# Cross attention in two layers: V made in 128-token products, emptied by two engines, its bias moved to the output's

## The chip, the cores and the metric

The kernel runs on one core of one Trainium2 chip. The time is the device time of one execution in microseconds (us). The core has five engines that take their instructions from queues of their own: TensorE (PE, with its weight loads shown apart as PEld), VectorE (DVE), ScalarE (ACT), GpSimd (POOL) and SyncE (SP), which issues all DMA transfers here. They wait for one another by semaphores only. SBUF is the on-chip memory of 128 partitions; PSUM is the memory into which TensorE writes its products.

## The reference, cut to what matters

There are 16 batches of x and ctx (called g in the kernel), each [128 channels, 1024 tokens]. Layer 0 is attention over channels, in both directions, and gives an x of the same shape. Layer 1 takes ctx as query, key and value, in chunks of 64 tokens and 8 heads of 16 channels:

```python
def _chunk_attn(q, k, v, masks, W_in, b_in, W_out, b_out):
    Wq, Wk, Wv = jnp.split(W_in, 3, axis=0)
    bq, bk, bv = jnp.split(b_in, 3, axis=0)
    def proj(t, W, b):
        t = t.transpose(0, 2, 1) @ W.T + b
        return t.reshape(N, nc, CHUNK, H, Dh)
    qh = proj(q, Wq, bq)
    kh = proj(k, Wk, bk)
    vh = proj(v, Wv, bv)
    scores = jnp.einsum('bnqhd,bnkhd->bnhqk', qh, kh) * scale
    scores = scores + jnp.where(km[:, :, None, None, :] > 0, 0.0, NEG)
    attn = jax.nn.softmax(scores, axis=-1)
    out = jnp.einsum('bnhqk,bnkhd->bnqhd', attn, vh).reshape(N, T, C)
    out = out @ W_out.T + b_out
    return out.transpose(0, 2, 1) * masks
out = _chunk_attn(q, k, v, masks, W_in, b_in, W_out, b_out) + x
mu = jnp.mean(out, axis=2, keepdims=True)
var = jnp.mean(jnp.square(out - mu), axis=2, keepdims=True)
return (out - mu) * jax.lax.rsqrt(var + EPS)
```

The rows of `attn` sum to 1, so the bias bv adds bv to each row of the attention's output and W_out bv to each row of the product behind it.

## The kernel before

The program is written out by hand for 16 batches with no loop on the chip. Each engine has one block, and in it a `body` that is called for the start (START), for batches 0 to 15, and for the end. Body b works on the attention of batch b, on layer 0 of batch b, on the projections of batch b+1 (the "front": products q0, q1, k0, k1, V0, V1) and on the output of batch b-1 (the "back": rb1, wo0, wo1). The digit is the half of the 1024 tokens.

TensorE goes through a batch in four stages s of 256 tokens. A stage has, in this order: the scores of stage s (`scores`, L882), the bf16 scores of stage s+1 from which a maximum is taken (`max_scores`, L868 and L872), the subtraction of the maximum by a product (`shift`, L890), then the products that the table `PLACE` (L34) lists for this stage, and last the outputs of stage s (`outputs`, L904, and the softmax's sums in `dn`, L915). Stage 1 holds A, q0, S, q1, V0; stage 2 holds QA, wo0, rb0, V1, PM; stage 3 holds y0, wo1, y1. All products of `PLACE` are written in turn to two PSUM banks, `misc0` and `misc1`. A product may start (`put`) when the one before it in its bank has been emptied (`evicted`), and the engine that empties it waits for it (`take`).

V is made with the tokens on the partitions. For each 64 tokens there are two matmuls (L837), one for the even heads into partitions 0 to 63 and one for the odd heads into 64 to 127, which is 16 matmuls for a half. VectorE empties them with two additions of the bias tile `bv` (L656), one for each 64 partitions, into `Vz`, where the channels of the other heads stay zero. In stage 2 VectorE goes on, in order: R from wo0 (L578), On by rb0 (L688), the maxima of stage 3 (L671), V1 (L656), then the weights of layer 0's last product, WYG and WYX from PM (L639), WYh (L642, a cast) and WYl (L644, a subtraction). TensorE waits for WYl before y0. POOL spreads the maxima into `mex` (L384), adds Y to R (L392) and splits fp32 operands into two parts (L282, L397).

ScalarE empties q and k with their bias (L453, L468), casts them to bf16 (L459, L474), takes the exponentials (L511), and empties PV and y. SP sends `qs` and `kb` to the spread tiles `Qz` and `Kz`, 8 transfers each.

At the start ScalarE clears `Qz0` (L441), VectorE `Vz[:, 0]` (L563), POOL `Vz[:, 1]`, `Qz1` and `Kz1` (L370 to L374). VectorE spreads the first K itself (`spread_first`, L663), then empties V0, takes the first maxima and empties V1. At the end VectorE's order is: R from wo1 of batch 14 (L578), the first half of batch 15's output, which needs the mask that SP loads behind that step (L303), the reciprocals for its second half (`recips`, L677 to L681), the sum of the first half (L586), On by rb1 (L688), the statistics of batch 14 (L599, L606), the second half, the scaling of batch 14's R (L611), the statistics of batch 15 and its scaling. POOL computes 1/sqrt in `root` (L401, L403).

## Time and profile before

| | us |
|---|---|
| median of 3 runs | 485.58 (485.23 to 485.91) |
| the profiled execution, its own time | 485.16 |
| its span, from the first instruction to the last | 483.4 |
| PE busy | 449.1 (93%) |
| DVE busy | 360.6 (75%) |
| POOL busy | 263.0 (54%) |
| ACT busy | 249.6 (52%) |

The profiled execution's time is 1.8 us more than its span. A batch takes 28.42 us in the middle of the program: the outputs of stage 1 begin at 228.74 us and, one batch later, at 257.16 us. The page's chain that ended last is PE for 66%, DVE for 17% and ACT for 7% of the span. A line's time in a group is the sum over its instructions; two neighbouring instructions of an engine can overlap in the records by some hundredths of a us, so the distance of starts tells more exactly what one costs.

### The profile page before, as it was taken

The numbers are of one execution on the slowest core, as the hardware profiler recorded it, in microseconds if no ns is written. First come the engines' busy times: TensorE is split into PE (matmuls) and PEld (weight loads), VectorE is DVE, ScalarE is ACT, GpSimd is POOL, SyncE is SP. The second block draws the span as 40 slices with busy tenths as digits, with TensorE's granted clock in tenths as the row PEclk, the third lists the DMA queues.
The fourth block names the chain that finished last, engine by engine and source line by source line (L and its number), as shares of the span: only waits on it lengthen the run. The fifth ranks groups of instructions, "written<-read, shape, count | busy, mean of one in ns | idle before, by whom it ended". The sixth has DMA issues, their size and how long they took to land.

```text
span 483.4 us, 19997 instructions
## 1 busy us (share of the span) xinstructions
PE 449.1 (93%) x8602; PEld 332.0 (69%) x8602; DVE 360.6 (75%) x640; ACT 249.6 (52%) x579; POOL 263.0 (54%) x261
## 2 busy tenths in 40 slices
PE   5799999999999999999999999999999999999972
PEld 2677767777676776767677676777777677777640
DVE  8748577867778786787878777787877778676745
ACT  6374736456373555727445473645647364564420
POOL 6526455573754657375464746546474654746331
PEclk9899999999999999999999999999999999999995
DMA  6744345463644545364454546554354555433112
GB/s 207 229 135 111 113 90 178 106 181 118 152 165 99 177 105 167 128 152 165 104 178 94 155 146 131 188 105 179 94 151 150 129 185 113 176 91 111 47 45 87
DMA packets 22839, 65.64 MB, mean 136 GB/s; under 512 B 5664, under 2 KB 6048, under 8 KB 22752
## 3 DMA queue, kind: packets, MB, share of 16 engines
q1 hardware_dynamic: 22752, 64.37, 46.3%
q8 instruction: 68, 1.11, 0.9%
q14 instruction: 19, 0.16, 0.1%
HBM read 43.64 MB, written 8.39 MB: 108 GB/s over the span
## 4 chain that ended last, share of the span: by engine, by line
PE 66%; DVE 17%; ACT 7%; issue 7%; DMA 2%; POOL 1%; DVEq 0%; POOLq 0%; ACTq 0%; SPq 0%
PE sc L882 10%; PE misc L781 7%; PE misc L791 6%; PE misc L816 6%; PE pv L904 5%; PE sc L890 5%; PE misc L783 5%; PE misc L782 5%; DVE Vz L656 4%; PE dn L915 4%; DVE nmx L671 4%; PE misc L837 3%; DVE WYh L642 3%; ACT PT L511 3%; PE misc L924 2%
## 5 line engine op out<-in xcount | busy, mean ns | idle before, releaser
L384 POOL TENSOR_TENSOR mex<-nmx,i2b 128x512 bf16<-128x512 bf16 x128 | 130.7, 1043 | 157.3 <-DVE nmx L671 157.3
L511 ACT ACTIVATE PT<-sc,nb 128x256 f32<-128x256 f32 x256 | 107.5, 477 | 154.4 <-PE sc L890 154.4
L671 DVE TENSOR_REDUCE nmx<-mx 128x8 bf16<-128x512 f32 x128 | 81.9, 680 | 6.4 <-PE mx L872 6.4
L882 PE MATMUL sc<-Qz,ks 64*64 64x128 f32 x2048 | 71.4, 277 | 2.0 <-DVE nmx L671 2.0
L882 PEld LDWEIGHTS sc<-Qz,ks 64*64 64x64 f32 x2048 | 55.8, 134 | 14.7 <-issue 12.5
L656 DVE TENSOR_TENSOR Vz<-misc,bv 64x512 f32<-64x512 f32 x64 | 43.3, 677 | 0.5
L904 PEld LDWEIGHTS pv<-PT,Vz 128*32 128x32 f32 x2048 | 31.6, 109 | 16.7 <-issue 11.7
L282 POOL TENSOR_TENSOR Gl<-G,Gh 128x512 fp32r<-128x512 f32 x30 | 37.5, 1272 | 9.4 <-DVE Gh L700 9.4
L904 PE MATMUL pv<-PT,Vz 128*32 128x64 f32 x2048 | 42.0, 222 | 0.0
L578 DVE SCALAR_TENSOR_TENSOR R<-misc,first,maskb 128x512 f32<-128x512 f32 x30 | 22.5, 751 | 25.5 <-PE misc L783 25.5
L837 PEld LDWEIGHTS misc<-first,G 128*64 128x64 f32 x1024 | 32.4, 138 | 12.2 <-DVE Ssb L626 5.5
L915 PE MATMUL dn<-PT,third 128*32 128x128 f32 x1024 | 40.1, 273 | 0.3 <-issue 0.3
L392 POOL TENSOR_TENSOR R<-R,Y 128x512 f32<-128x512 f32 x30 | 38.4, 1279 | 2.4 <-DVE R L578 2.4
L890 PE MATMUL sc<-mex,bones 128*128 128x512 bf16 x128 | 39.3, 388 | 0.3 <-POOL mex L384 0.3
L837 PE MATMUL misc<-first,G 128*64 128x64 f32 x1024 | 36.6, 225 | 3.0 <-DVE R L578 3.0
L397 POOL TENSOR_TENSOR Odl<-On,Odh 128x512 fp32r<-128x512 f32 x30 | 38.5, 1283 | 0.0
L688 DVE TENSOR_TENSOR On<-On,misc 128x512 f32<-128x512 f32 x32 | 21.9, 683 | 22.3 <-PE misc L924 22.3
L495 ACT COPY Y<-misc 128x512 f32<-128x512 f32 x32 | 18.8, 587 | 35.6 <-PE misc L816 35.6
L700 DVE CAST Gh<-G 128x1024 fp32r<-128x1024 f32 x16 | 22.8, 1428 | 16.4 <-PE misc L816 15.1
L791 PEld LDWEIGHTS misc<-GT,XT 128*128 128x128 f32 x256 | 31.3, 193 | 2.5 <-issue 0.3
L781 PE MATMUL misc<-Gh,Wh 128*128 128x512 f32 x60 | 29.6, 493 | 3.6 <-ACT qs L453 3.6
L816 PE MATMUL misc<-X,WYX 128*128 128x512 f32 x64 | 32.7, 592 | 0.0
(105 smaller groups left out, 854.4 us busy)
## 6 DMA issues: line engine op xcount, KB each, us to landing
G<-g_in SPq DMA_DIRECT2D x16, 512.0 KB, 4.0
XT<-xT_in SPq DMA_DIRECT2D x16, 512.0 KB, 3.6
GT<-gT_in SPq DMA_DIRECT2D x16, 512.0 KB, 4.6
Qz<-qs SPq DMA_DIRECT2D x128, 64.0 KB, 2.4
X<-x_in SPq DMA_DIRECT2D x16, 512.0 KB, 4.8
maskb<-mask_in SPq DMA_DIRECT2D x16, 512.0 KB, 4.4
y_out<-R SPq DMA_DIRECT2D x15, 512.0 KB, 2.7
Kz<-kb SPq DMA_DIRECT2D x120, 32.0 KB, 2.3
```

The lines of the kernel that those rows point to most:

```text
L384: nc.gpsimd.tensor_tensor(mex[:, n % 2, r], nmx[:, n % 2, r, :, None].to_broadcast([C, 2 * HR, CH]), i2b[:, None, :].to_broadcast([C, 2 * ...
L511: nc.scalar.activation(PT[:, n % 2, c].rearrange("p (r a) q -> p r (a q)", r=RG), SC[:, :, C * c:C * c + C], ACT.Exp, bias=col).then_inc(e ...
L656: ins = nc.vector.tensor_tensor(o, s, bias, ALU.add)
L671: nc.vector.tensor_reduce(nmx[:, n % 2, r, :], MX[r][:].rearrange("p (h k) -> p h k", k=CH), AX_X, ALU.max, negate=True).then_inc(mx_taken, 1)
L781: pe.matmul(dst[:], wh, th, start=True, stop=False)
L791: ins = pe.matmul(dst[:, 0:C], XT[:, C * t:C * t + C], GT[:, C * t:C * t + C], start=(t == 0), stop=(t == T // C - 1))
L816: ins = pe.matmul(dst[:], WYX[:], X[:, cols], start=False, stop=True)
L837: ins = pe.matmul(dst[CH * e:CH * e + CH, CH * t:CH * t + CH], G[:, c0:c0 + CH], WQKV[:, 2, :].rearrange("p (h e d) -> p e h d", e=2, d=D) ...
L882: pe.matmul(SC[o, r, C * c:C * c + C], ks[k, par, tokens(s, c)], slots(Qz[par][k, :, tokens(s, c)], e), start=(c == 0), stop=False, skip_g ...
L890: pe.matmul(SC[:, r], bones[:].rearrange("p c k -> p (c k)"), mex[:, n % 2, r].rearrange("p h q -> p (h q)"), start=False, stop=True, skip ...
L904: pe.matmul(PVb[32 * h:32 * h + 32, c0:c0 + CH], Vz[:, par, CQ * s + c, h].rearrange("p e d -> p (e d)"), PT[:, n % 2, c, h], start=True, ...
L915: ins = pe.matmul(DN[32 * h:32 * h + 32, 0:2 * CH], gather[:, part], PT[:, n % 2, 2 * pp:2 * pp + 2, h], start=(part == 0), stop=(part == ...
```

## The change

V's products: four matmuls (`C` = 128 tokens each, all 128 channels) in place of 16 for a half. The tokens of two chunks then lie on partitions 0 to 63 and 64 to 127. ScalarE empties the lower 64 partitions, VectorE the upper 64, each with two copies (even and odd heads) without a bias, and the bank is free when both have counted up (`OUTS`). The bias of V is multiplied by `WO` in one product of one column, `bo`, in stage 0 of body 0, and added to the output's bias. At the start the clearing is dealt out anew, and the first maxima stand before V0. At the end the statistics of batch 14 come first, POOL scales its R, and the mask's use comes behind the reciprocals. The batch index is a plain number now; that renames much and moves nothing.

```diff
-            sp.dma_start(bv[:], b_v.to_broadcast([C, C])).then_inc(bv_in, 16)
+            sp.dma_start(WO[:], wo).then_inc(wo_in, 16)
...
-            pool.memset(Vz[:, 1], 0.0).then_inc(setup_pool, 1)
+            pool.memset(Qz1[:], 0.0).then_inc(zeroed_pool, 1)
             pool.memset(halfneg[:], -0.5).then_inc(setup_pool, 1)
             pool.memset(epsc[:], EPS).then_inc(setup_pool, 1)
-            pool.memset(Qz1[:], 0.0).then_inc(zeroed_pool, 1)
-            pool.memset(Kz1[:].bitcast(F32), 0.0).then_inc(zeroed_pool, 1)
...
                     root(before(LAST))
+                    pool.wait_ge(rstd_done, B - 1)
+                    nc.gpsimd.tensor_scalar(R[:], R[:], mv[:, 0:1], rstd[:, 0:1], ALU.subtract, ALU.mult).then_inc(normed, 1)
                     root(LAST)
...
             nc.scalar.copy(Qz0[:], zero[:, :, None].to_broadcast([C, HR, T])).then_inc(zeroed_act, 1)
+            nc.scalar.copy(Kz1[:], zero[:, :, None].to_broadcast([C, HR, T])).then_inc(zeroed_act, 1)
...
+        def v_home(n, j, c, e):
+
+            return Vz[CH * e:CH * e + CH, n].rearrange("p (t c) h e d -> p c e t h d", c=2)[:, c, e, 4 * j:4 * j + 4]
+
+        def v_made(src, c, e):
+
+            return src[CH * c:CH * c + CH, :].rearrange("p (t h e d) -> p e t h d", h=HP, e=2, d=D)[:, e]
...
+            def evict_v(at, j):
+                src = take(act, at, f"V{j}")
+                past(act, pv_done, at, NQ, 0, 0)
+                if at.b() < 0:
+                    act.wait_ge(zeroed_dve, 1)
+                for e in range(2):
+                    ins = nc.scalar.copy(v_home(nxt(at), j, 0, e), v_made(src, 0, e))
+                ins.then_inc(out_sem(at, f"V{j}"), 1)
...
                     narrow_q(at, 0)
+                    evict_v(at, 0)
                     narrow_q(at, 1)
                 raw(at, 0)
                 exps(at, 2, 0)
                 layer0(at, "QA")
                 exps(at, 2, 1, 2, 3)
+                if more:
+                    evict_v(at, 1)
...
-            dve.memset(Vz[:, 0], 0.0).then_inc(zeroed_dve, 1)
+            dve.memset(Vz[:], 0.0).then_inc(zeroed_dve, 1)
...
-                    for c in range(2):
-                        rows = slice(CH * c, CH * c + CH)
-                        o = Vz[rows, n, 8 * j:8 * j + 8, :, c, :]
-                        s = src[rows, :].rearrange("p (n h d) -> p n h d", n=8, d=D)
-                        bias = bv[rows, :].rearrange("p (h e d) -> p e h d", e=2, d=D)[:, c, None].to_broadcast([CH, 8, HP, D])
-                        ins = nc.vector.tensor_tensor(o, s, bias, ALU.add)
+                    for e in range(2):
+                        ins = nc.vector.tensor_copy(v_home(n, j, 1, e), v_made(src, 1, e))
...
+                    maxima(At(0), 0)
                     front(at, "V0")
-                    maxima(At(0, 0), 0)
                     front(at, "V1")
...
+                    norm(before(LAST))
+                    recips(before(LAST), 1)
                     masked(LAST, last_R, 0)
-                    recips(before(LAST), 1)
+                    normalise(before(LAST), 1, LAST)
                     last_added(0)
-                    normalise(before(LAST), 1, LAST)
-                    norm(before(LAST))
                     masked(LAST, last_R, 1)
                     last_added(1)
-                    scale_out(before(LAST))
                     norm(LAST)
                     scale_out(LAST)
...
+                if not back:
+                    src = take(dve, at, "bo")
+                    nc.vector.tensor_tensor(bo[:], src[:, 0:1], bcol[:, 2:3], ALU.add).then_inc(out_sem(at, "bo"), 1)
...
-                    for t in range(8):
-                        c0 = HALF * int(name[1]) + CH * t
-                        for e in range(2):
-                            ins = pe.matmul(dst[CH * e:CH * e + CH, CH * t:CH * t + CH], G[:, c0:c0 + CH],
-                                            WQKV[:, 2, :].rearrange("p (h e d) -> p e h d", e=2, d=D)[:, e], start=True, stop=True)
+                    for t in range(4):
+                        c0 = HALF * int(name[1]) + C * t
+                        ins = pe.matmul(dst[:, C * t:C * t + C], G[:, c0:c0 + C], WQKV[:, 2, :], start=True, stop=True)
+                if name == "bo":
+                    pe.wait_ge(wo_in, 16)
+                    ins = pe.matmul(dst[:, 0:1], WO[:], bcol[:, 4:5], start=True, stop=True)
```

VectorE in stage 2 of a body with both front and back, before (64x32x16 is 64 partitions of 32 runs of 16 elements):

```order
L578 SCALAR_TENSOR_TENSOR R<-misc,first,maskb 128x512
L688 TENSOR_TENSOR On<-On,misc 128x512
L671 TENSOR_REDUCE nmx<-mx 128x8 x2
L656 TENSOR_TENSOR Vz<-misc,bv 64x32x16 x2
L639 TENSOR_TENSOR WYG<-misc,second 128x128
L639 TENSOR_TENSOR WYX<-misc,second 128x128
L642 CAST WYh<-WYG 128x128
L644 TENSOR_TENSOR WYl<-WYG,WYh 128x128
```

The same place after the change:

```order
L591 SCALAR_TENSOR_TENSOR R<-misc,bo,maskb 128x512
L697 TENSOR_TENSOR On<-On,misc 128x512
L680 TENSOR_REDUCE nmx<-mx 128x8 x2
L665 COPY Vz<-misc 64x4x4x16 x2
L652 TENSOR_TENSOR WYG<-misc,second 128x128
L652 TENSOR_TENSOR WYX<-misc,second 128x128
L655 CAST WYh<-WYG 128x128
L657 TENSOR_TENSOR WYl<-WYG,WYh 128x128
```

The order is the same; the two instructions for V have half the elements (4x4x16, 256 a partition) and read no bias.

VectorE at the end of the program, before, from R of batch 14's second half (`G` holds batch 15's output):

```order
L578 SCALAR_TENSOR_TENSOR R<-misc,first,maskb 128x512
L578 SCALAR_TENSOR_TENSOR G<-misc,first,maskb 128x512
L677 RECIPROCAL rc<-dn 128x128
L679 CAST rch<-rc 128x128
L681 SCALAR_TENSOR_TENSOR rcs<-rch,third,rc 128x128
L586 TENSOR_TENSOR G<-G,Y 128x512
L588 BN_STATS last_stats<-G 128x6
L688 TENSOR_TENSOR On<-On,misc 128x512
L599 BN_STATS stats<-R 128x6 x2
L605 MEMSET carrier 128x1
L606 BN_AGGR mv<-stats 128x2
L578 SCALAR_TENSOR_TENSOR G<-misc,first,maskb 128x512
```

The same place after the change:

```order
L591 SCALAR_TENSOR_TENSOR R<-misc,bo,maskb 128x512
L609 BN_STATS stats<-R 128x6 x2
L618 MEMSET carrier 128x1
L619 BN_AGGR mv<-stats 128x2
L686 RECIPROCAL rc<-dn 128x128
L688 CAST rch<-rc 128x128
L690 SCALAR_TENSOR_TENSOR rcs<-rch,third,rc 128x128
L591 SCALAR_TENSOR_TENSOR G<-misc,bo,maskb 128x512
L697 TENSOR_TENSOR On<-On,misc 128x512
L599 TENSOR_TENSOR G<-G,Y 128x512
L601 BN_STATS last_stats<-G 128x6
L591 SCALAR_TENSOR_TENSOR G<-misc,bo,maskb 128x512
```

The statistics of batch 14 now stand ahead of the reciprocals, the first use of the mask behind them, and On ahead of the first half's sum.

ScalarE at the start, before, and then after the change:

```order
L441 ACT_TABLE_LOAD
L441 COPY Qz<-zero 128x4096
L443 ACTIVATE first<-first 128x1
L453 ACTIVATE qs<-misc,first 128x512 x2
L468 ACTIVATE ks<-misc,first 128x512
```

```order
L438 ACT_TABLE_LOAD
L438 COPY Qz<-zero 128x4096
L439 CAST Kz<-zero 128x4096
L441 ACTIVATE first<-first 128x1
L451 ACTIVATE qs<-misc,first 128x512 x2
L466 ACTIVATE ks<-misc,first 128x512
```

A second clearing of 4096 elements a partition stands ahead of the first eviction of q.

## Rows read from the trace of the kernel before

**Rows 1.** One batch: stretch, us, busy us by engine, PEclk, DMA, GB/s.

```profile
225.10:253.50 28.40, 27.62 (x540) 20.62 (x539) 22.03 (x39) 15.24 (x37) 16.39 (x17) 1.00 0.51 142
```

**Rows 2.** Waits: who for whom, us in total, times, longest.

```profile
PE misc L781 <- DVE WYl L644: 3.0, 14, 0.2
```

**Rows 3.** Timeline of PE: start, us, instructions, idle before.

```profile
233.88 1.15 PE L837 MATMUL misc<-first,G 128*64 128x64 f32 x32 [0.22 <-DVE R L578]
234.96 0.49 PE L808 MATMUL misc<-Asb,second 128*128 128x128 f32 x2
235.29 0.39 PE L809 MATMUL misc<-Asb,second 128*128 128x128 f32 x2
...
238.93 0.47 PE L781 MATMUL misc<-Gh,WYh 128*128 128x512 f32 x1 [0.22 <-DVE WYl L644]
...
246.08 1.95 PE L791 MATMUL misc<-GT,XT 128*128 128x128 f32 x16
247.78 0.48 PE L781 MATMUL misc<-Gh,Wh 128*128 128x512 f32 x1
```

**Rows 4.** Timeline of DVE, the same batch.

```profile
235.53 1.38 DVE L656 TENSOR_TENSOR Vz<-misc,bv 64x512 f32<-64x512 f32 x2
...
237.47 0.99 DVE L642 CAST WYh<-WYG 128x128 fp32r<-128x128 f32 x1
238.49 0.29 DVE L644 TENSOR_TENSOR WYl<-WYG,WYh 128x128 fp32r<-128x128 f32 x1
...
246.32 1.26 DVE L681 SCALAR_TENSOR_TENSOR rcs<-rch,third,rc 128x128 fp32r<-128x128 f32 x1
```

**Rows 5.** Timeline of POOL, the same batch.

```profile
235.10 2.04 POOL L384 TENSOR_TENSOR mex<-nmx,i2b 128x512 bf16<-128x512 bf16 x2 [5.06 <-DVE nmx L671]
237.10 1.28 POOL L392 TENSOR_TENSOR R<-R,Y 128x512 f32<-128x512 f32 x1
...
244.93 2.50 POOL L282 TENSOR_TENSOR Gl<-G,Gh 128x512 fp32r<-128x512 f32 x2 [0.63 <-DVE Gh L700]
```

**Rows 6.** Groups by form: busy us, mean ns of one, idle before.

```profile
L626 DVE SCALAR_TENSOR_TENSOR Ssb<-misc,second 128x256 f32<-128x256 f32 x16 | 6.6, 415 | 2.1 <-PE misc L801 2.1
L441 ACT COPY Qz<-zero 128x4096 f32<-128x4096 f32 x1 | 3.6, 3603 | 0.0
```

**Rows 7.** Timeline of ACT, ahead of stage 2's exponentials.

```profile
231.88 0.47 ACT L511 ACTIVATE PT<-sc,nb 128x256 f32<-128x256 f32 x1 [1.20 <-PE sc L890]
```

**Rows 8.** Timelines of ACT, DVE and PE at the start.

```profile
7.46 0.69 ACT L453 ACTIVATE qs<-misc,first 128x512 f32<-128x512 f32 x1 [1.73 <-PE misc L830]
...
10.81 0.69 ACT L468 ACTIVATE ks<-misc,first 128x512 f32<-128x512 f32 x1 [1.02 <-PE misc L830]
...
13.52 1.68 DVE L663 TENSOR_SCALAR Kz<-kb,first 128x1024 bf16<-128x1024 bf16 x4 [1.52 <-ACT kb L474]
...
15.52 0.42 PE L872 MATMUL mx<-Kz,qb 64*64 64x128 bf16 x16
17.96 1.87 PE L882 MATMUL sc<-Qz,ks 64*64 64x128 f32 x32 [2.03 <-DVE nmx L671]
```

**Rows 9.** Timelines of POOL, ACT, DVE and PE at the end.

```profile
465.14 1.27 POOL L392 TENSOR_TENSOR R<-R,Y 128x512 f32<-128x512 f32 x1 [2.41 <-DVE R L578]
...
467.96 0.59 ACT L501 COPY On<-pv 128x512 f32<-128x512 f32 x1 [1.32 <-PE dn L915]
...
468.84 0.75 DVE L578 SCALAR_TENSOR_TENSOR G<-misc,first,maskb 128x512 f32<-128x512 f32 x1 [3.84 <-DMA maskb<-mask_in]
...
470.75 0.35 DVE L681 SCALAR_TENSOR_TENSOR rcs<-rch,third,rc 128x128 fp32r<-128x128 f32 x1
...
472.35 0.67 DVE L688 TENSOR_TENSOR On<-On,misc 128x512 f32<-128x512 f32 x1
...
473.16 2.04 PE L940 MATMUL misc<-On,WO 128*128 128x512 f32 x2 [1.28 <-DVE On L688]
...
479.51 0.81 DVE L611 TENSOR_SCALAR G<-G,mv,rstd 128x1024 f32<-128x1024 f32 x1 [0.93 <-POOL rstd L403]
```

More of the change, by code:

```diff
@@ L36, with names_of, program @@
 BACK = ["rb1", "wo0", "wo1"]
-FIRST_BODY = [name for name in ORDER if name not in BACK]
-LAST_BODY = [name for name in ORDER if name not in FRONT]
 END = ["wo0", "rb1", "wo1"]
-USES = len(ORDER)
-FIRST = 3 * C + 2 * D + CH + 2 * CH + HR + 4
+OUTS = {"V0": 2, "V1": 2}
+FIRST = 3 * C + 2 * D + CH + 2 * CH + HR + 5
 THIRD = C + 4 * C + 4
-def program(nc, x, g, xT, gT, mask, mask_ck, w_first, w_second, w_third, wo, b_v, out):
+def names_of(b):
+    if b < 0:
+        return FRONT
+    if b == B:
+        return END
+    if b == 0:
+        return [{"rb1": "bo"}.get(name, name) for name in ORDER if name == "rb1" or name not in BACK]
+    return [name for name in ORDER if not (b == B - 1 and name in FRONT)]
+def program(nc, x, g, xT, gT, mask, mask_ck, w_first, w_second, w_third, wo, out):
     with ExitStack() as ctx:
@@ L67, in program @@
         chosen = first[:, at0 + 2 * D + CH:at0 + 2 * D + 3 * CH].rearrange("p (c k) -> p c k", c=2)
-        own = first[:, FIRST - 4 - HR:FIRST - 4]
-        bcol = first[:, FIRST - 4:FIRST]
+        own = first[:, FIRST - 5 - HR:FIRST - 5]
+        bcol = first[:, FIRST - 5:FIRST]
         Wh, Wl = sb("Wh", [C, 2, C], F32R), sb("Wl", [C, 2, C], F32R)
@@ L203, in wait_use @@
-        def wait_use(eng, sems, at, name, back):
-            bank, turn, base = use(at, name)
-            if isinstance(base, int) and base + turn + back <= 0:
-                return
-            eng.wait_ge(sems[bank], base + (turn + back))
+                return self.n + shift
+        def past(eng, s, at, per, shift, extra):
+            if per * at.b(shift) + extra > 0:
+                eng.wait_ge(s, per * at.b(shift) + extra)
+        uses, counts = {}, [[0, 0] for _ in misc]
+        for b in range(-1, B + 1):
+            for name in names_of(b):
+                bank = len(uses) % len(misc)
+                uses[b, name] = (bank, *counts[bank])
+                counts[bank][0] += 1
+                counts[bank][1] += OUTS.get(name, 1)
@@ L209, in take @@
+        def use(at, name):
+            return uses[at.b(), name]
+        def wait_use(eng, sems, at, name, back):
+            bank, made, out = use(at, name)
+            if sems is misc_ready:
+                eng.wait_ge(sems[bank], made + 1)
+            elif out + back * OUTS.get(name, 1) > 0:
+                eng.wait_ge(sems[bank], out + back * OUTS.get(name, 1))
         def take(eng, at, name):
@@ L324, in body @@
                 n = nxt(at)
-                more = at is START or at.b(2) < B
-                back = at is not START and at.b() > 0
-                if at is not START and has_front(at):
+                more = at.b() < 0 or at.b(2) < B
+                back = at.b() >= 0 and at.b() > 0
+                if at.b() >= 0 and has_front(at):
                     wait_use(sp, misc_ready, at, "M", 1)
@@ L359, in body @@
                     load_mask(at.b())
-                if at is not START and has_front(at):
+                if at.b() >= 0 and has_front(at):
                     wait_use(sp, misc_ready, at, "y1", 1)
@@ L414, in body @@
                 more = has_front(at)
-                back = not at.first(-1)
+                back = not at.b() < 1
                 if more:
@@ L418, in body @@
                 spread_max(at, 1)
-                if not at.first(-2):
+                if not at.b() < 2:
                     root(before(at))
@@ L446, in evict_q @@
             def evict_q(at, j):
[L447 removed]
+                src = take(act, at, f"q{j}")
                 if j == 0:
@@ L697, in high_g @@
                 past(dve, g_in, at, 16, 1, 16)
-                if at is not START and not is_b(at, 0):
+                if at.b() >= 0 and not at.b() == 0:
                     wait_use(dve, misc_ready, before(at), "y1", 1)
```

153 lines of the change are left out of this document (63 added, 90 removed).

## The prediction

> **What bounds the kernel now.** I read the busy times by stretch first. Over one batch in the middle, 28.40 us, PE is busy 27.62 us at a granted clock of 1.00 (full speed, 2.4 GHz); the next engine, DVE, is busy 22.03, POOL 16.39 and ACT 15.24 [rows 1]. So TensorE's own work sets the pace, and what is taken off it comes back in full unless its next wait is for something that does not move with it. Hence the list of waits second: TensorE waits for VectorE's WYl in 14 of the 16 batches, 3.0 us in all [rows 2]. It is the one wait that lies behind the changed VectorE work. Third I read TensorE's instructions in order of time, to see what V costs and where the wait stands [rows 3], and VectorE and POOL beside them [rows 4, 5].
>
> **V on TensorE.** V1's 32 records (two to a matmul) begin at 233.88 and the next product at 234.96: 1.08 us for a half [rows 3]. The nearest row for the new form is M's: 8 matmuls of 128x128 columns in fp32, stationary operand from a DMA-loaded tile as here, from 246.08 to 247.78, 1.70 us, 0.2125 each [rows 3]. Four make 0.85, so a half saves 0.23. The other bound is the product that stands next to V1: from 234.96 to 235.29 one such matmul takes 0.33 [rows 3], which would make 1.32, 0.24 more than now. I take the run of eight, since V also is an unbroken run with one moving operand, and keep the other as a rival. V0 has the same count and shapes. Bodies 0 to 14 have both halves: 15 x 2 x 0.23 = 6.9 us, if nothing holds TensorE back behind them.
>
> **What holds it back.** V0's saving brings the outputs of stage 1 forward; wo0, R and the maxima follow, all fed by TensorE, so all move by 0.23. The wait of 0.22 before V1 is for R, which itself waits for TensorE [rows 3]: it stays. Behind V1 it is different. VectorE goes R, On, maxima, V1, WYG, WYX, WYh, WYl, and this chain, not V1's product, releases y0 at 238.93. It moves by 0.23 from V0; the rest must come from the eviction. Now V1 takes 1.38 for two instructions of 512 a partition [rows 4]. The nearest row to 256 a partition out of PSUM is 0.415 [rows 6], so two make 0.83 and 0.55 is saved. WYh would be handed over at 237.47 - 0.23 - 0.55 = 236.69.
>
> There POOL comes in. WYh began at 237.47, took 0.99 and ended at 238.46, 0.08 behind the end of POOL's addition (237.10 + 1.28 = 238.38) [rows 4, 5]; WYl, with as many elements, took 0.29 with POOL idle. In the same way rcs, a VectorE operation on two SBUF inputs, took 1.26 and ended at 247.58, 0.15 behind POOL's 247.43 [rows 4, 5]. So these operations wait for the running POOL instruction. Moved by 0.23, POOL's second mex ends at 235.10 + 2.04 - 0.23 = 236.91 and its addition at 238.15. WYh gets in at 236.91 and ends at about 236.99; WYl then meets the addition and ends at 238.15 + 0.15 = 238.30, 0.48 earlier than its 238.78 now. TensorE is free for y0 at 238.93 - 0.22 - 0.46 = 238.25 and, with the hand-over of 0.15 as now, starts at 238.45, also 0.48 earlier. Both halves' saving is kept, and the wait of about 0.2 stays. In 14 bodies 0.48 and in body 0 0.46: 7.2 us.
>
> **ScalarE's copies.** Each of V's halves gives ScalarE two copies of 256 a partition; an exponential of that size takes 0.47 [rows 7], so at most 0.94 for a half. The one for V0 stands ahead of stage 2's exponentials, before which ScalarE now idles 1.20 waiting for the scores [rows 7]; the scores come 0.23 earlier, so 0.97 is left and it just fits. Without this cover an exponential would be some tenths late, and the outputs that need it only come at the end of the stage. V1's copies lie in the idle time ahead of stage 3. Cost: nothing; ends 0 and 0.1 for a batch. VectorE is 22.03 of 28.40 busy and gets lighter.
>
> **The start.** Clearing 4096 a partition takes ScalarE 3.60 [rows 6]. It was free at 7.46 - 1.73 = 5.73 and is now free at 9.33, so q0 is emptied 1.87 later, to 10.02. There are two banks, so k0's product waits for that. Products come 1.68 apart ((10.81 - 7.46) / 2) [rows 8], so k0 is ready at 10.05 + 1.68 = 11.73, 0.92 later. If k1 costs another 1.68, its cast and the K spread, now from 13.52, shift by up to 1.35. Against that V0 no longer stands between: from the end of the spread, 15.20, to the first scores, 17.96, go 2.76 [rows 8], of which the maxima's products take 0.74 (to 15.94), and VectorE's V0 1.38, leaving 1.38 for the maxima. Without V0 it is 0.74 + 1.38 = 2.12, 0.64 less. Net: +0.3 to +0.7, taken +0.6. The q transfers leave later as well, by 0.4 to 0.7, and would give the same. The clearing done by POOL before was done sooner and holds VectorE's first casts no longer; they are not late in either kernel. bo is one product of one column; it needs the bank of k0, whose eviction takes 0.69 [rows 8]: 0 to 0.7, taken 0.3. Sum of the start: +0.9, from -1 (if the engine clock, low at the first scores, 1.87 for 32 records, does better) to +2.
>
> **The end.** POOL's last sum is done at 465.14 + 1.27 = 466.41; two statistics, at 0.67 for a pass over 512 as On [rows 9], are over at about 467.9, about when PV's sums are there (467.96). So the reciprocals start at 468.0 and not at 469.59, behind the mask. They took 1.51 to 471.10. But VectorE idles 0.93 from the statistics to POOL's root [rows 9], and POOL's new scaling then begins at about 469.0, just when VectorE's cast rch is due. For 1024 a partition with one tensor as input POOL's nearest row is 1.28 for 512 with two [rows 5], so at most 2.56; VectorE does it in 0.81 [rows 9], the lower end. I take 1.7: rch and rcs are held to 470.7 and done by 471.1, as now. The Trainium skill says this too: in "SBUF — State Buffer", section "Who interferes with whom", whichever of such a VectorE operation and a POOL instruction starts first has the shared ports for its whole length and the other is blocked; the rows of the middle agree. By a POOL free of that rule the end would be 1.5 better.
>
> From rcs to On went 1.25, with the first half's sum between; now the masked first half (0.75) fills the time of rb1's product and On follows at about 0.9: 0.35 gained. The last product (2.04, from 473.16) moves with it, and VectorE's scaling of R, which stands between the last half's statistics and their sum and has the shape of the last one, 0.81 [rows 9], is gone. Together -1.2; ends: -0.3 with 2.56 on POOL, -2.7 if rch and rcs get in first (1.55 + 0.35 + 0.80).
>
> **Sum.** 485.16 - 7.2 + 0.9 - 1.2 = 477.7 against the profiled execution (span 483.4 to about 475.9). The median of the runs is 0.42 above that execution, so the forecast is 478.0.
>
> **Rivals.**
> - Half of the gain is lost at WYl. If VectorE's two copies take over 1.05 together, WYh is handed over after 236.91, meets POOL's addition and ends at 238.23, and WYl at 238.53: only 0.23 a body stays, V0's. 15 x 0.23 = 3.5: 485.6 - 3.5 + 0.9 - 1.2 = 481.8. For it: the access is in runs of 16 elements on 64 partitions. Against: so it is now, and 1.38 / 2 is what 512 elements cost elsewhere (On 0.67).
> - More is gained. WYl gets its port ahead of POOL's addition and the wait of 0.22 goes as well: 6.9 + 14 x 0.22 = 10.0, so 475.3, and 473.8 with the end unhindered. Against: rows 4 and 5 show POOL's next instruction starting at once.
> - Slower: the weight loads of 128 columns are not hidden and a V matmul costs what the one beside V1 does, 0.33. The place is V on TensorE, the price 0.24 a half, 30 halves 7.2: 485.6 + 7.2 + 0.9 - 1.2 = 492.5. It turns from gain to loss at 0.27 a matmul. Against: the run of eight at 0.2125.
>
> **How the numbers follow.** Forecast 0.68, half lost 0.15, more gained 0.11, slower 0.06. About 0.2% (1 us) is what a measurement of this kernel can tell from no change. The first three are all faster; between 484.6 and 486.6 lies only a mix of exposed loads, 0.03. Slower 0.06, faster 0.91. The range takes in the bounds of start and end (+1.1 and +0.9, -1.9 and -1.5) and most of both neighbours: 474.5 to 481.8.
>
> **What would show it.** V's 128x128 rows on PE spaced 0.21; a batch of 27.94 us where it was 28.42; TensorE's wait for WYl still at 0.2 with WYh short and WYl near 1.2 or more; ScalarE's wait ahead of stage 2's exponentials small but there; first scores near 18.6; at the end rch or rcs stretched beside a POOL scaling of 1 to 2.6 us. A V matmul at 0.27 or more, or exponentials that TensorE waits for, would make the forecast wrong.

## The result, and the profile after

The changed kernel takes 479.39 us (median of 4 runs, 478.42 to 480.58) where the kernel before takes 485.47 (485.23 to 485.91): a ratio of 0.9884, 95% interval 0.9865 to 0.9902, so 1.2% faster. Its profiled execution took 479.6 us, with a span of 477.8. The forecast was 478.0 with a range of 474.5 to 481.8. The total is close, but the sum under it is not: the middle of the program gave less than half of what was figured, and the start and the end gave more.

The page of the changed kernel: the span, and the busy time of each engine with its share and number of instructions.

```profile
span 477.8 us, 18558 instructions
...
PE 445.2 (93%) x7836; PEld 328.9 (69%) x7836; DVE 347.2 (73%) x640; ACT 276.7 (58%) x644; POOL 263.9 (55%) x260
```

VectorE is lighter by 13.4 us and ScalarE heavier by 27.1, as the change wants it, and TensorE still sets the pace at 93%.

The span was 483.4 and is 477.8, 5.6 less. The first product M of a body and the last `dn` cut it into four parts, and each can be held against its term of the prediction (start times from the timelines of TensorE):

| part | before | after | difference | predicted |
|---|---|---|---|---|
| start, and body 0 up to M of body 1 | 47.23 | 47.24 | 0.0 | +0.9 - 0.46 = +0.4 |
| M of body 1 to M of body 15 | 397.93 | 394.94 | -3.0 | 14 x -0.48 = -6.7 |
| M of body 15 to the last `dn` | 22.12 | 21.43 | -0.7 | 0 |
| from there to the end of the span | 16.12 | 14.19 | -1.9 | -1.2 |

**The middle.** A batch takes 28.23 us where it took 28.42. TensorE after, around the two halves of V and y0 (start, us, instructions, and in brackets the idle time before and what ended it):

```profile
226.31 1.16 PE L846 MATMUL misc<-first,G 128*128 128x128 f32 x8
227.39 0.65 PE L915 MATMUL pv<-PT,Vz 128*32 128x64 f32 x32
...
232.54 1.16 PE L846 MATMUL misc<-first,G 128*128 128x128 f32 x8 [0.22 <-DVE R L591]
233.53 0.39 PE L818 MATMUL misc<-Asb,second 128*128 128x128 f32 x2
233.75 0.39 PE L819 MATMUL misc<-Asb,second 128*128 128x128 f32 x2
234.07 0.65 PE L915 MATMUL pv<-PT,Vz 128*32 128x64 f32 x32
...
237.38 0.47 PE L791 MATMUL misc<-Gh,WYh 128*128 128x512 f32 x1 [0.21 <-DVE WYl L657]
237.69 0.40 PE L792 MATMUL misc<-Gl,WYh 128*128 128x512 f32 x1
```

V0 costs 227.39 - 226.31 = 1.08 us, as much as its 32 records did before: it saves nothing in the middle of the program. V1 costs 233.53 - 232.54 = 0.99, and with PM behind it 1.53 to 234.07, where [rows 3] have 1.08 and 1.72 (233.88 to the outputs at 235.60). So TensorE's own work is shorter by 0.19 in a batch, all of it at V1 and PM. y0 comes 4.84 behind the start of V1, where it came 5.05 behind [rows 3]. These 0.21 are, within the rounding, what a batch gained. While TensorE waits for WYl, it is this hand-over that sets the batch, and not TensorE's own work between V1 and y0 (e3 and e7 below). VectorE and POOL in the same stretch:

```profile
234.31 0.87 DVE L665 COPY Vz<-misc 64x256 f32<-64x256 f32 x2
...
235.73 0.23 DVE L655 CAST WYh<-WYG 128x128 fp32r<-128x128 f32 x1
235.99 1.24 DVE L657 TENSOR_TENSOR WYl<-WYG,WYh 128x128 fp32r<-128x128 f32 x1
...
233.76 2.04 POOL L379 TENSOR_TENSOR mex<-nmx,i2b 128x512 bf16<-128x512 bf16 x2 [5.07 <-DVE nmx L680]
235.75 1.33 POOL L387 TENSOR_TENSOR R<-R,Y 128x512 f32<-128x512 f32 x1
```

This part came out as foretold. Against [rows 4], V1 takes VectorE 0.87 for 1.38, WYh slips in as mex ends, and WYl is the one that is now held: 1.24 long, over at 237.23, 0.15 behind POOL's addition (237.08). Before, WYh was held in that way and WYl was short. TensorE's wait is the same, as the list of waits says (compare [rows 2]):

```profile
PE misc L791 <- DVE WYl L657: 2.9, 14, 0.2
```

ScalarE takes the other half of V ahead of stage 2's exponentials and still idles there, 0.43 where it idled 1.20 [rows 7]:

```profile
228.23 0.74 ACT L480 COPY Vz<-misc 64x256 f32<-64x256 f32 x2
...
230.53 0.47 ACT L517 ACTIVATE PT<-sc,nb 128x256 f32<-128x256 f32 x1 [0.43 <-PE sc L901]
```

**The start.** The first scores begin at 19.19, 1.23 later than at 17.96 [rows 8], and yet M of body 0 begins 0.34 earlier, at 21.11 where it was 21.45. TensorE of the changed kernel, and below it the stretch from 18 to 21 us (its length, the busy time of PE, PEld, DVE, ACT, POOL, the granted clock, DMA share and GB/s):

```profile
19.19 1.10 PE L893 MATMUL sc<-Qz,ks 64*64 64x128 f32 x32 [1.47 <-DVE nmx L680]
...
21.11 1.95 PE L801 MATMUL misc<-GT,XT 128*128 128x128 f32 x16
...
24.20 0.50 PE L791 MATMUL misc<-Gh,Wh 128*128 128x512 f32 x1 [0.27 <-POOL Gl L279]
...
25.01 0.28 PE L849 MATMUL misc<-first,WO 128*128 128x1 f32 x2
...
18.00:21.00 3.00, 1.81 (x54) 1.61 (x55) 2.88 (x7) 0.00 (x0) 2.04 (x2) 1.00 0.96 377
```

The same stretch before:

```profile
18.00:21.00 3.00, 3.00 (x53) 2.41 (x54) 2.22 (x4) 0.00 (x0) 2.37 (x3) 0.52 1.01 383
```

From the first scores to M went 3.49 before, at a granted clock near 0.5 (its 1.2 GHz level), and 1.92 after at 1.00. In body 0 a wait for Gl (0.27) and `bo` (0.2 from its start to the next) give the lead of 0.34 back, and M of body 1 is where it was. The 1.23 itself is uncertain: e2, e3, e7 and c2 have the same start as the changed kernel, and their first scores come at 17.76 to 17.78. There K's two products took 1.98 us from 10.00 on, and here 3.78, both at a recorded clock of 1.00. What sets that is open.

**The last body.** Its 0.7 is no gain of the change. The kernel before stood still once in body 15's stage 0, for nothing that the profile shows (TensorE before):

```profile
448.59 0.62 PE L915 MATMUL dn<-PT,third 128*32 128x128 f32 x10 [0.29 <-issue]
```

Such a loss of 0.6 to 0.9 us came once in some of the runs below too: in the last body of e6 (22.37 for this part) and of c1 (22.45), and as one body of 28.63 among bodies of 27.97 in e8. So a single difference of that size is not read as an effect in what follows.

**The end.** VectorE, POOL and TensorE after:

```profile
465.55 1.17 DVE L690 SCALAR_TENSOR_TENSOR rcs<-rch,third,rc 128x128 fp32r<-128x128 f32 x1
...
467.54 0.69 DVE L697 TENSOR_TENSOR On<-On,misc 128x512 f32<-128x512 f32 x1 [0.16 <-PE misc L935]
...
473.93 0.81 DVE L624 TENSOR_SCALAR G<-G,mv,rstd 128x1024 f32<-128x1024 f32 x1 [0.95 <-POOL rstd L398]
...
465.32 3.85 POOL L408 TENSOR_SCALAR R<-R,mv,rstd 128x1024 f32<-128x1024 f32 x1
...
468.37 2.04 PE L951 MATMUL misc<-On,WO 128*128 128x512 f32 x2 [0.87 <-DVE On L697]
```

Counted from the last `dn` (467.28 before, 463.61 after): rcs ends at 3.11 for 3.82, On begins at 3.93 for 5.07, the last scaling at 10.32 for 12.23 [rows 9]. So 0.71 came up to rcs, 0.43 from there to On, and 0.77 behind it, where VectorE's scaling of R stood.

### The profile page after: what moved, and what is told of

It is laid out like the page before. It is cut to its first block, busy times and chain, and to the rows that moved or that the text cites. A ratio compares the mean times of both kernels' runs of the same rounds, so it can differ in the third digit from the quotient of the medians.

```text
span 477.8 us, 18558 instructions
## 1 busy us (share of the span) xinstructions
PE 445.2 (93%) x7836; PEld 328.9 (69%) x7836; DVE 347.2 (73%) x640; ACT 276.7 (58%) x644; POOL 263.9 (55%) x260
## 3 DMA queue, kind: packets, MB, share of 16 engines
q8 instruction: 62, 1.02, 0.9%
## 4 chain that ended last, share of the span: by engine, by line
PE 65%; DVE 16%; ACT 9%; issue 7%; POOL 2%; DVEq 0%; POOLq 0%; ACTq 0%
PE sc L893 10%; PE misc L791 7%; PE misc L826 6%; PE pv L915 6%; PE misc L801 6%; PE sc L901 5%; PE misc L793 5%; PE misc L792 4%; PE dn L926 4%; DVE nmx L680 4%; DVE WYl L657 4%; PE misc L846 3%; DVE Vz L665 3%; ACT PT L517 3%; PE misc L935 2%
## 5 line engine op out<-in xcount | busy, mean ns | idle before, releaser
L591 DVE SCALAR_TENSOR_TENSOR R<-misc,bo,maskb 128x512 f32<-128x512 f32 x30 | 22.5, 751 | 30.5 <-PE misc L793 30.5
L846 PEld LDWEIGHTS misc<-first,G 128*128 128x128 f32 x256 | 31.4, 192 | 11.8 <-DVE Ssb L639 5.5
L846 PE MATMUL misc<-first,G 128*128 128x128 f32 x256 | 36.6, 287 | 3.0 <-DVE R L591 3.0
L686 DVE RECIPROCAL rc<-dn 128x128 f32<-128x128 f32 x32 | 30.4, 951 | 2.6 <-PE dn L926 2.1
```

The costliest lines, as they stand in the source:

```text
L846: ins = pe.matmul(dst[:, C * t:C * t + C], G[:, c0:c0 + C], WQKV[:, 2, :], start=True, stop=True)
```

## The experiments

All times below are of the profiled executions where a span or a start is named, and medians where a ratio stands. Runs without a ratio are single executions. Theory A, "in and out" in the expectations, is that V's four matmuls cost their 0.2125 only inside the run and pay more at its entry and exit. "dn" is the sums of the softmax, and "the end" the time from the last `dn` to the end of the span.

### e1: V alone

The start's clearing and the order of start and end are as before; V's products, copies and bias are as after. The part of the edit at the end, against the changed kernel:

```diff
-                    norm(before(LAST))
-                    recips(before(LAST), 1)
                     masked(LAST, last_R, 0)
-                    normalise(before(LAST), 1, LAST)
+                    recips(before(LAST), 1)
                     last_added(0)
+                    normalise(before(LAST), 1, LAST)
+                    norm(before(LAST))
```

> V as in the changed kernel (128-token products, halves emptied by ScalarE and VectorE, bias through W_out), but the order at the end and the clearing and order at the start as before. Theory: V's part is worth 0.19 us a batch, as the two traces differ in the middle (28.42 to 28.24), 14 to 15 batches, 2.7 to 3.0 us; the end (1.9 us) is worth its own. Then the span is 480 to 481, a batch 28.24, and from the last dn product to the end of the span 16.1 as before. Rival: VectorE's and ScalarE's lighter or heavier work moves the middle, and the end's gain comes from V's lighter eviction as well; then the end is shorter than 16.1 without the new order, and the span is near 478.

Measured: 481.14 us beside 484.83 for the kernel before, ratio 0.9919 (0.9894 to 0.9944). A batch is 28.24, M of body 1 starts at 47.26, and the end takes 16.14. So V alone makes the whole gain of the middle, the new start gives nothing by body 1 in these two executions (47.26 without it, 47.24 with it), and the end's 1.9 us are the end's own.

### e2: V's products made twice

```diff
-                    for t in range(4):
+                    for t in (0, 1, 2, 3, 0, 1, 2, 3):
```

> The changed kernel with every V product issued twice (the same four matmuls again, 8 in a run for a half). Theory 'in and out': inside a run a V matmul costs 0.2125 us as M's do, and what was missed is about 0.11 at the run's entry (the first load of 128 columns behind a wait) and about 0.11 at its exit into the 32-column products. Then a half costs 1.08 + 0.85 = 1.93 (V0) and a batch 28.24 + 1.70 = 29.94. Rival 'slow matmul': each V matmul costs 0.25 to 0.27 because its load of 128 columns is not hidden anywhere; then a half costs 2.0 to 2.16 and a batch 30.2 to 30.4.

Each half has eight matmuls here; the last four repeat the first. TensorE around V1:

```profile
241.52 2.05 PE L846 MATMUL misc<-first,G 128*128 128x128 f32 x16 [0.22 <-DVE R L591]
243.41 0.39 PE L818 MATMUL misc<-Asb,second 128*128 128x128 f32 x2
...
246.70 0.59 PE L791 MATMUL misc<-Gh,WYh 128*128 128x512 f32 x1
```

V1 is 1.89 long, 0.90 more for four matmuls: 0.225 each. The first four cost 0.99, so 0.09 of V1 is not theirs, or 0.14 by M's 0.2125. The whole took 498.91 us and a batch 29.57, 1.34 more, and not the 1.70 or more that was expected: with V1 longer, WYl is ready in time, y0 stands right behind the shift at 246.70 and its wait is gone. TensorE's own work grew by 0.90 for each half, 1.80, and the batch by 1.34: the vanished wait, recorded as 0.21, gave 0.46 back. That was the first sign of what e4 shows.

### e3: the same products from loads of 64 columns

```diff
-                        ins = pe.matmul(dst[:, C * t:C * t + C], G[:, c0:c0 + C], WQKV[:, 2, :], start=True, stop=True)
+                        for e in range(2):
+                            ins = pe.matmul(dst[CH * e:CH * e + CH, C * t:C * t + C], G[:, c0 + CH * e:c0 + CH * e + CH],
+                                            WQKV[:, 2, :], start=True, stop=True)
```

> The changed kernel with each 128-token matmul of V cut into two of 64 tokens (64 stationary columns, 128 moving columns) on the two column halves of the array; the PSUM layout and the evictions are unchanged. Theory 'in and out': the first load is half as long and the two halves run side by side, so a half costs about 0.95 to 1.0 for V0 where it is 1.08, and a batch 28.0 to 28.1. Rival 'slow matmul': twice as many matmuls and loads cost at least as much as now, 1.08 or more, and a batch is 28.24 or longer.

```profile
260.28 1.09 PE L847 MATMUL misc<-first,G 128*64 128x128 f32 x16 [0.22 <-DVE R L591]
261.31 0.49 PE L818 MATMUL misc<-Asb,second 128*128 128x128 f32 x2
...
265.13 0.48 PE L791 MATMUL misc<-Gh,WYh 128*128 128x512 f32 x1
```

V0 takes 1.02 for 1.08 and V1 1.03 for 0.99; a batch is 28.17 for 28.23. This lies between the two expectations. Half as wide a first load takes 0.06 off V0, about half of what an exposed load of 128 columns would be, but V1 has the same entry and gains nothing, and PM behind it pays more (0.64 for 0.54). The run weakly supports A and doesn't settle how the entry and the exit share the loss. It shows another thing more clearly. V1 and PM together take 0.14 longer, and yet y0 stands 4.85 behind V1's start, as in the changed kernel, and a batch is no longer: y0's wait shrank by as much. So the 0.19 that V1 and PM save in the changed kernel would not count by themselves there; what counts is when WYl is handed over.

### e4: POOL's addition ahead of the last maxima

WYl can't be held by an addition that is over before. In stage 2 POOL adds Y to R first and spreads the maxima then:

```diff
-                spread_max(at, 3)
                 if back:
                     tail(at, 0)
+                spread_max(at, 3)
```

> The changed kernel with POOL's addition of Y to the first half of R ahead of the spreading of the maxima of stage 3, in the time in which POOL idles 5 us; nothing else. Theory 'held by POOL': WYl takes 1.24 us only because it waits for that addition. Without it WYl is done about 1 us earlier, TensorE's wait of 0.21 before y0 goes, a batch takes 28.03, 14 x 0.21 = 2.9 us less in all: a span of 474.9. Rival: the maxima's spreading comes 0.1 to 0.3 later and another wait takes the place (WYh or WYl held by the second mex, or the shift of stage 3 late); then a batch stays at 28.2.

VectorE, POOL and TensorE of this kernel:

```profile
260.59 0.24 DVE L655 CAST WYh<-WYG 128x128 fp32r<-128x128 f32 x1
260.86 0.29 DVE L657 TENSOR_TENSOR WYl<-WYG,WYh 128x128 fp32r<-128x128 f32 x1
...
257.48 1.27 POOL L387 TENSOR_TENSOR R<-R,Y 128x512 f32<-128x512 f32 x1 [3.95 <-DVE R L591]
258.71 2.04 POOL L379 TENSOR_TENSOR mex<-nmx,i2b 128x512 bf16<-128x512 bf16 x2
...
257.39 1.16 PE L846 MATMUL misc<-first,G 128*128 128x128 f32 x8 [0.22 <-DVE R L591]
...
261.68 0.58 PE L791 MATMUL misc<-Gh,WYh 128*128 128x512 f32 x1
262.10 0.39 PE L792 MATMUL misc<-Gl,WYh 128*128 128x512 f32 x1
```

Both operations of VectorE are short: WYh comes just as mex ends (260.75), and WYl finds POOL idle. y0 waits for nothing. Its record now begins while the shift's still runs, so its place is better read from the product behind it: L792 begins 262.10 - 257.39 = 4.71 behind V1, and in the changed kernel 237.69 - 232.54 = 5.15. That is 0.44, and a batch is 27.79, also 0.44 less: twice the recorded wait of 0.21 that was expected. Measured: 473.92 us, ratio 0.9771 (0.9744 to 0.9798). Most of the other half lies in how a wait is recorded: it counts from the modelled end of the product before. A product that does not wait begins ahead of that end, as L819 does at 233.75, 0.17 before 233.53 + 0.39. So a recorded 0.21 is 0.38 of lost time by these rows, and 0.06 stays unexplained. The mechanism, that WYl is held by the addition and TensorE by WYl, is shown; the price read from the wait alone was half of the true one.

### e5: R of batch 14 scaled by VectorE at the end

```diff
-                    pool.wait_ge(rstd_done, B - 1)
-                    nc.gpsimd.tensor_scalar(R[:], R[:], mv[:, 0:1], rstd[:, 0:1], ALU.subtract, ALU.mult).then_inc(normed, 1)
...
                     last_added(0)
+                    scale_out(before(LAST))
                     masked(LAST, last_R, 1)
```

> The changed kernel with the scaling of batch 14's R back on VectorE, in its gap of 0.90 us behind the first half's statistics; POOL has no scaling. Theory 'held by POOL': rcs took 1.17 instead of 0.35 because POOL's scaling of 3.85 us had begun; without it rcs, the spread of the reciprocals, On and the last product come 0.8 us earlier and the scaling of 0.81 fits the gap: from the last dn product to the span's end 13.4 where it was 14.2. Rival: rcs is slow for another reason, or the scaling does not fit the gap; then 14.2 or more.

```profile
465.63 0.35 DVE L688 SCALAR_TENSOR_TENSOR rcs<-rch,third,rc 128x128 fp32r<-128x128 f32 x1
...
467.63 1.10 PE L950 MATMUL misc<-On,WO 128*128 128x512 f32 x2 [0.87 <-DVE On L695]
```

From the last `dn` (463.69) to the end of the span it takes 13.11 for 14.19. rcs is 0.35 long for 1.17, which is 0.82 earlier for all that follows: POOL's scaling did hold it. The last product is 1.10 long at a granted clock of 0.96, where it was 2.04 at 0.50, another 0.94. VectorE's own scaling (0.80, from 468.73) takes part of both back, and the last scaling begins 1.12 earlier, counted from `dn`. The run took 478.56 us, one execution, so its total says little; the rows carry the verdict.

### e6: the other K spread cleared by VectorE

```diff
-            nc.scalar.copy(Kz1[:], zero[:, :, None].to_broadcast([C, HR, T])).then_inc(zeroed_act, 1)
...
+                    dve.memset(Kz1[:].bitcast(F32), 0.0).then_inc(zeroed_dve, 1)
```

> The changed kernel with Kz1 cleared by VectorE, in its idle time before the K spread, instead of by ScalarE ahead of q0's eviction. Theory 'covered start': q0 is emptied 1.9 us earlier and the first scores start near 17.5 instead of 19.2, but the first layer-0 product of body 1 stays at 47.0 to 47.3 us as in all kernels so far, because the clock at the first scores falls to half speed again (0.5 in 16 to 22 us) or the transfers are late. Rival 'start counts': the 1.2 to 1.9 us come through, and that product starts at 45.5 to 46.

TensorE, then the stretch with its granted clock:

```profile
17.28 1.45 PE L893 MATMUL sc<-Qz,ks 64*64 64x128 f32 x32 [1.48 <-DVE nmx L679]
...
20.35 1.85 PE L801 MATMUL misc<-GT,XT 128*128 128x128 f32 x11
...
18.00:21.00 3.00, 3.00 (x42) 2.31 (x35) 2.88 (x6) 0.40 (x2) 2.01 (x3) 0.50 1.01 412
```

ScalarE empties q0 at 7.34 and not at 9.26, so its clearing did hold q0, as the prediction had it. The first scores come at 17.28, 1.91 earlier than after. How much of that is the clearing isn't settled: in e2, e3, e7 and c2, which have the clearing on ScalarE, they come at 17.76 to 17.78, only 0.5 later than here. M of body 0 (20.35) gains 0.76 on the changed kernel, which lies within the spread of kernels with the same start (19.68 to 21.11), and M of body 1 (46.59) gains 0.65; the clock fell to 0.50 between scores and M. That is neither of the two results expected. What decides whether it falls there stays open: from 18 to 21 us it was 1.00 in the changed kernel, e2, e4, e5, e7, c1 and c2, and 0.50 to 0.58 before and in e1, e3, e8 and here.

### e7: VectorE empties all of V

```diff
-OUTS = {"V0": 2, "V1": 2}
+OUTS = {}
...
-                    for e in range(2):
-                        ins = nc.vector.tensor_copy(v_home(n, j, 1, e), v_made(src, 1, e))
+                    for c in range(2):
+                        for e in range(2):
+                            ins = nc.vector.tensor_copy(v_home(n, j, c, e), v_made(src, c, e))
```

> The changed kernel with all four copies of each V half on VectorE and none on ScalarE. Theory: V1's eviction then takes 1.7 us instead of 0.87 on the chain that releases y0; WYh is handed over 0.85 later, at the time POOL's addition runs, ends with it, and WYl 0.3 behind: y0 waits about 0.2 longer than in the changed kernel and a batch takes 28.4 to 28.5, no better than the kernel before. Rival: VectorE has room (27% idle), the halves on ScalarE are worth nothing, and a batch stays at 28.24.

```profile
237.09 1.72 DVE L660 COPY Vz<-misc 64x256 f32<-64x256 f32 x4
...
240.48 0.47 PE L786 MATMUL misc<-Gh,WYh 128*128 128x512 f32 x1 [0.43 <-DVE WYl L651]
```

A batch is 28.45, as long as in the kernel before (28.42), though TensorE runs V as in the changed kernel: y0 now waits 0.43. So the products alone are worth nothing here, and ScalarE's half of the copies brings the 0.22 in a batch. The reverse, the old products with the copies split, was not run; by e3, TensorE's longer work would hide in y0's wait, so most of the gain of the middle might come without the new products. The run took 483.95 us.

### e8: the addition first, in the kernel before

The same move as in e4, with V as it was (16 matmuls and two additions of 0.69).

> The kernel before with POOL's addition of Y to the first half of R ahead of the maxima's spreading of stage 3, and nothing else of the change. In the changed kernel that move took 0.44 a batch though the wait was 0.21 in the records. Theory 'a wait costs its load too': behind a wait the weight load is not hidden, so a removed wait gives back 0.2 more; here too the batch falls by 0.44, from 28.42 to 27.98, and the span to about 477. The difference that then is left to the changed kernel with the same move (27.79) is V's alone, 0.19. Rival: VectorE's V1 of 1.38 us still keeps WYl behind TensorE, and the batch falls by 0.2 or less.

Measured: 479.0 us beside 484.95, ratio 0.9886 (0.9868 to 0.9905), a batch 27.97. VectorE:

```profile
262.44 0.29 DVE L644 TENSOR_TENSOR WYl<-WYG,WYh 128x128 fp32r<-128x128 f32 x1
```

One line moved in the kernel before is worth as much as the whole change. And with that hold gone in both, V's products are worth 27.97 - 27.79 = 0.18 in a batch, which is TensorE's own 0.19 in the rows above.

### c1: a faster version: addition first, R scaled by ScalarE

Beside the moved addition, POOL makes -mean x rstd from three one-column operations and ScalarE does the scaling:

```diff
+                    act.wait_ge(less_ready, 3)
+                    nc.scalar.activation(R[:], R[:], ACT.Identity, bias=less[:], scale=rstd[:]).then_inc(normed, 1)
```

> The changed kernel with POOL's addition ahead of stage 3's maxima (as in the run that did only this) and the scaling of batch 14's R at the end on ScalarE, as R times rstd minus mean times rstd, where it holds neither VectorE nor its ports. Theory: the two parts add up. A batch 27.79 as with the addition alone; the end, from the last dn product to the span's end, 14.2 minus 1.1 (rcs not held, as with the scaling on VectorE) minus up to 0.6 (VectorE has no scaling in front of the last masked half), 12.5 to 13.1. Span 470 to 471, time 472.3. Rival: the ports are held by something else there, or ScalarE's scaling comes too late for the second statistics; then the end stays at 13.1 to 14.2.

Measured: 473.43 us (5 runs), ratio 0.974 (0.9719 to 0.9761), a batch 27.79. The end took 13.75 and missed its 12.5 to 13.1. rcs is free (0.35), and ScalarE's scaling takes 1.24, but rb1's product and the last one ran slowly, with a granted clock of 0.59 and 0.50:

```profile
460.82 0.93 PE L944 MATMUL misc<-rcs,scatter 128*128 128x128 f32 x4 [1.85 <-DVE rcs L699]
462.62 2.05 PE L960 MATMUL misc<-On,WO 128*128 128x512 f32 x2 [0.87 <-DVE On L706]
```

The clock is what made it miss: c2 below has the same end, ran both products at 1.00 and took 12.48 from `dn` on. c1 took longer than the 472.3 expected, but beats both kernels. Against e4 (473.92, measured in other runs) no difference can be claimed.

### c2: the same with V0 ahead of q1

V0 then takes over the wait that q1 had, so one of the stage's waits falls away, and it stands before a product of 512 columns and not before the outputs' 32-column ones.

```diff
-PLACE = {0: ["M", "k0", "k1", "rb1"], 1: ["A", "q0", "S", "q1", "V0"], 2: ["QA", "wo0", "rb0", "V1", "PM"],
+PLACE = {0: ["M", "k0", "k1", "rb1"], 1: ["A", "q0", "S", "V0", "q1"], 2: ["QA", "wo0", "rb0", "V1", "PM"],
```

> The same with V0's product ahead of q1's in stage 1, so that of the two waits there (TensorE 0.24 for q0's bank, and V0's first load for S's bank) one falls into V0's run. Theory 'a load behind a wait is not hidden': one wait and one exposed load less, 0.15 to 0.4 a batch, a batch of 27.4 to 27.65 and a span 2 to 6 us shorter than its neighbour's. Rival: q1 comes 1 us later, and its eviction, the transfers to Qz or ScalarE's order (V0's copies stand behind the exponentials of layer 0) make a new wait; then a batch stays at 27.8 or gets longer.

Measured: 475.68 us, ratio 0.9787 (0.9763 to 0.981), a batch 27.97, 0.18 longer and not shorter. TensorE:

```profile
223.71 1.16 PE L855 MATMUL misc<-first,G 128*128 128x128 f32 x8 [0.24 <-ACT qs L458]
224.66 0.50 PE L800 MATMUL misc<-Gh,Wh 128*128 128x512 f32 x1
...
230.35 0.66 PE L944 MATMUL misc<-rcs,scatter 128*128 128x128 f32 x4 [0.32 <-ACT Asb L504]
```

V0 itself is 0.95 long where it was 1.08, so its place does set part of its cost: an exit to a product of 512 columns is 0.13 cheaper than one to the outputs. The outputs of stage 1 begin 0.19 earlier in the batch than in c1, as much as was expected. But q1's eviction now stands ahead of layer 0's exponentials on ScalarE (L499), and what hangs on these comes late: rb0 waits 0.32 in TensorE and begins 0.33 later in the batch than in c1. V1's wait for R (0.22) is gone for it, but 0.17 more is lost before stage 2's `dn`. The order's gain was lost to new waits.

## Why the prediction was right or wrong

- **V on TensorE: the step that failed.** "Four make 0.85, so a half saves 0.23" took the mean of M's run of eight as the price of a run of four. V0 measured 1.08 and V1 0.99, so V0 is at the 0.27 a matmul that the prediction named as the turn from gain to loss. Inside V's run a matmul costs 0.2235 by the starts of its records (two of 0.1117) and 0.225 by e2, a little over M's 0.2125. M's mean is that low since its last record, at 246.23 in the changed kernel, is followed by the product of 512 columns after 0.03; M pays at neither border. A row that showed the border was read, and given to the slower rival alone: L808 right behind V1 took 0.33; L809 behind it took 0.31 to the outputs [rows 3]. After the change V has those borders, V0 both. For V0 the term was 0.23 x 15 = 3.5 us and came out as 0.1 in body 0 and 0.0 in the others. V1 saves 0.09, and PM another 0.10 since it lost one border (0.54 for 0.64). What the entry is shows in TensorE's weight loads of the changed kernel: V1's and V0's first ones begin only when a wait ends, V1's together with its product at 232.54. V0's wait, for S's bank, stands in the list of loads alone. It delays V0 by 0.14 in both kernels: V0 begins 0.38 behind the product ahead of it (225.93 to 226.31), and in body 0, where its loads wait for nothing, 0.24 (30.80 to 31.04).

```profile
226.30 0.97 PEld L846 LDWEIGHTS misc<-first,G 128*128 128x128 f32 x8 [0.42 <-DVE Ssb L639]
...
232.53 0.41 PEld L846 LDWEIGHTS misc<-first,G 128*128 128x128 f32 x3 [0.36 <-DVE R L591]
```

In body 0 V0 also costs only 0.98 and not 1.08 (TensorE after):

```profile
31.04 1.05 PE L846 MATMUL misc<-first,G 128*128 128x128 f32 x8
32.02 0.65 PE L915 MATMUL pv<-PT,Vz 128*32 128x64 f32 x32
```

So the entry behind a wait costs 0.10 here. Four matmuls at 0.2235 make 0.89, which leaves 0.09 of the 1.08 for the exit to the outputs; the exit to a product of 512 columns was 0.13 cheaper (c2).

The Trainium skill, in "TensorE: Matmul & The Clock Gate", section "LDWEIGHTS (loading the stationary operand)", gives a load 1 ns for every 1.2 of its columns, 107 ns for 128; as an estimate from it, 0.85 and one exposed load at each border make 1.06 for V0. The trace agrees, with 1.08 measured.

- **WYh and WYl: right.** Counted from V1's start, the prediction had y0 at 238.45 - 233.65 = 4.80 and it is at 4.84. VectorE's copies take 0.87 (0.83 predicted), WYh slips in at mex's end, WYl is held to 0.15 behind the addition, and the wait of 0.2 stays. So the second half of the gain (0.25, measured 0.21) came, and e7 shows that ScalarE's copies carry it. It is nearly all that a batch gained.
- **What the wait was worth.** The rival "more gained" priced TensorE's wait at the recorded 0.22. Taking it away gave 0.44 in a batch in one kernel and 0.45 (28.42 to 27.97) in the other. Of that, 0.38 follows from the rows, since the wait is counted from the modelled end of the product before, and a product that does not wait starts 0.17 ahead of such an end.
- **ScalarE's copies: right.** Cost 0. Of the 1.20 of cover V0's two copies take 0.74, and 0.43 is left. The prediction had at most 0.94 of 0.97 used; its 0.23 from earlier scores did not come. No exponential is late.
- **The start: right in mechanism, wrong in sum.** q0 was held as foretold, but the scores were put near 18.6 and came at 19.19: K's spread moved by 1.78 (13.52 to 15.30) and not by up to 1.35. With K's products at the speed that they had in e2 the scores would have come 1.4 earlier, so the size of this term rests on a speed that no edit set. The clock paid for it: at 1.00 the work from the scores to M took 1.57 less. +0.4 was due by body 1, 0.0 came. The bound of -1 had named this, but the value chosen did not.
- **The end: right in kind, too small.** -0.35 for On's place came as -0.43, -0.81 for the scaling as -0.77, and -0.71 came up to rcs, where 0 was figured. The step that missed is "rch and rcs are held to 470.7". POOL's scaling took not 1.7 and not at most 2.56, but 3.85, from 465.32 to 469.17. Yet rcs ended at 466.72, in the middle of it. Had rcs been blocked for POOL's whole instruction, as the prediction had it, it would have ended behind 469.17, 2.4 us later. In the Trainium skill, "SBUF — State Buffer", section "Who interferes with whom", the whole length is said of VectorE's two-port modes; of a VectorE instruction with two inputs from SBUF, as rcs and WYl are, it says that it contends with POOL's reads. Here rcs was held (1.17 for 0.35, and free again in e5), but only for a part. In the middle, WYl did end just behind the addition. Beside two instructions of POOL of different kind VectorE thus fared differently, and which part of them holds it stays open.
- **The total.** -3.7 missing in the middle, against it 0.4 at the start, 0.7 at the end and 0.7 that the kernel before had lost to a stall in its last body: 477.7 figured for the profiled execution and 479.6 measured. The forecast was near because these errors had opposite signs, not because the terms held.

## What to carry to other kernels

Price a short run of fp32 matmuls by its neighbours too: here 0.22 us for each with 128 columns on both sides inside the run, 0.10 more at an entry behind a wait, and 0.09 more at an exit to the 32-column products, but not at one to a product of 512 columns. A wait that TensorE has in every batch costs more than the 0.2 recorded, here twice, so look first at who delays the engine it waits for: a line moved on POOL, which is busy for 55% of the span, was worth as much as a whole new form of V. While such a wait stands, time saved on TensorE ahead of it is swallowed by it. And an engine's new copies are only free while they stand ahead of a wait of its own that is longer than they are.

## What the runs showed of the hardware

- POOL's subtract-and-multiply over 128x1024 fp32, with two scalars a partition, took 3.85 us; VectorE does it in 0.81 and ScalarE in 1.24 as one activation. POOL's addition of two inputs of 512 takes 1.28, so the number of inputs was no guide.
- TensorE's granted clock fell to 0.5 in the first 25 us in some kernels and stayed at 1.00 in others with nearly the same work, which was worth 1.57 us from the first scores to M. K's two products before that took 1.98 us in four kernels and 3.58 to 3.78 in four others with the same start, all at a recorded clock of 1.00. At the end it decided between 1.10 and 2.04 for the last product.
- Single stalls of 0.6 to 0.9 us with no releaser came in one body of 4 of the 12 profiled executions (before, e6, e8, c1), in body 13 of e8 and in the last body of the others. Each kernel was profiled once, so whether the kernel sets the place is not shown.
